# Parameters turned on TensorE, three scale chains, W2 and b2 centred, z's squares on ScalarE

## The diff under test

Small parameters (taps, ema, b1, bo1) are no longer loaded with one element per partition: they are loaded as 14 contiguous rows, transposed once on TensorE (`rows_turn`) and copied to columns (`rows_keep`). The ema row, Wo2, bo2, gamma and beta are now loaded by SyncE's queue, W1 ahead of the last pair of tiles of x. ScalarE does one small gelu behind its loads. The scale of W1 no longer waits for W2: the chains of taps, W1 and W2 are separate, and W1's split is in two parts (router and ninth expert first). The first batch's statistics come in spans of 2, 3 and 3 tiles instead of 4 and 4. The rows of W2 and b2 are centred (`w2_mean`, `w2_high`), so that z's mean is that of xn's part alone and known early (`zmean`); `z_stats` and `bn_aggr` on VectorE make way for `z_square`, a Square with a sum on ScalarE. In the last group each tile has its own variance, gamma and the closing multiply-add are done on VectorE, and GpSimd adds beta to the gated output. `unit` of batch 0 goes to GpSimd. The order of the steps on every engine comes from a new table of explicit turns (it has no entry for a step that is 0), and the stores have turns of their own.

```diff
+TURNS = dict(
+    rows_turn=(2,),
+    rows_keep=(12,),
+    tap_max=(14,),
+    tap_turn=(4,),
...
+    row_stats=(1, 2, 4, 5, 6, 7, 21, 22, 30, 31, 32, 36, 39, 42, 44, 63, 97, 98, 99, 101, 102, 104, 109, 110, 121,
+        131, 132, 160, 173, 175, 180, 181),
+    variance=(3, 9, 26, 0, 0, 65, 0, 0, 120, 0, 0, 188),
...
+        at += [(turn, name, args) for turn, args in zip(TURNS[name], instances(name, batches, groups, counts)) if turn]
...
+        spans = (slice(0, 2), slice(2, 5), slice(5, NT))
+
+        def span_of(t):
+
+            return next(h for h, rows in enumerate(spans) if t < rows.stop)
+
         def normed_together(n, h):
 
+            if n == 0:
+                return spans[h]
+            return slice(0, NT) if h == len(spans) - 1 else None
+
+        def span_no(n, h):
+
+            return n + len(spans) if n else h + 1
...
-        small_loads = [
-            (kmix[:, :, k], mix_k[:, k * P:(k + 1) * P].rearrange("j p -> p j")) for k in range(KD)
-        ] + [
+        row_loads = [
+            (rows[0:6, :], mix_k.rearrange("j (k p) -> (j k) p", p=P)),
+            (rows[6:8, :], ema.rearrange("(k p) -> k p", p=P)),
+            (rows[8:12, :], b1[0:2 * NJ, :].rearrange("(j a) m -> j (a m)", a=2)),
+            (rows[12:13, 0:M], b1[E - 1:E, :]),
+            (rows[13:14, M:2 * M], bo1.rearrange("(o m) -> o m", o=1)),
+        ]
+        knob_loads = [
             (knobs[:, 0:1], log_tau.partition_broadcast(P)),
             (knobs[:, 1:2], log_blend.partition_broadcast(P)),
             (knobs[:, 2:3], logit_seq.partition_broadcast(P)),
-            (ema_row[:, :], ema.partition_broadcast(P)),
-            (ema_col[:, :], ema.rearrange("(k p) -> p k", p=P)),
         ]
-        w1_loads = []
-        for k in range(KD):
-            w1_loads += [
-                (w1s[:, k, 0:EM].rearrange("p (e m) -> p e m", e=E),
-                 W1[:, k * P:(k + 1) * P, :].rearrange("e p m -> p e m")),
-                (w1s[:, k, EM:EM + M], Wo1[k * P:(k + 1) * P, :]),
-            ]
+        w1_loads = [
+            (w1s[:, k, 0:EM].rearrange("p (e m) -> p e m", e=E),
+             W1[:, k * P:(k + 1) * P, :].rearrange("e p m -> p e m")) for k in range(KD)
+        ] + [(w1s[:, :, EM:EM + M], Wo1.rearrange("(k p) m -> p k m", p=P))]
         w2_loads = [
...
         def _(sp):
             xv = x.rearrange("b (t p) d -> b p t d", p=P)
             for i in range(NT // 2):
+                if i == NT // 2 - 1:
+                    for dst, src in w1_loads:
+                        sp.dma_start(dst, src).then_inc(w1_loaded, 16)
                 sp.dma_start(x_sb[:, 0, 2 * i:2 * i + 2], xv[0, :, 2 * i:2 * i + 2]).then_inc(x0_loaded[i], 16)
-            for dst, src in w1_loads:
-                sp.dma_start(dst, src).then_inc(w1_loaded, 16)
+            sp.dma_start(ema_row[:, :], ema.partition_broadcast(P)).then_inc(ema_loaded, 16)
+            for dst, src in router_loads:
+                sp.dma_start(dst, src).then_inc(router_loaded, 16)
             for n in range(1, B):
                 sp.dma_start(x_sb[:, n], xv[n]).then_inc(x_loaded[n - 1], 16)
+                if n == 1:
+                    for dst, src in affine_loads:
+                        sp.dma_start(dst, src).then_inc(affine_loaded, 16)
...
+            def unit(n, t):
+                if n == 0:
+                    if t % GT == 0:
+                        pool.wait_ge(rn_ready, half_no(n, t // GT))
+                    pool.wait_ge(gelu_done, t + 1)
+                    need(pool, tu_done, t - 3)
+                    nc.gpsimd.tensor_scalar(unit_st[:, t % 4], out_sb[:, n, t], rnorm[:, n % 2, t:t + 1], None,
+                                            ALU.mult).then_inc(unit0_ready, 1)
...
+            def z_invert(G, i):
+                g, t = G % NG, z_span(G, i)
+                if t:
+                    pool.wait_ge(zve_ready, z_no(G, i))
+                    nc.gpsimd.tensor_tensor(zr[:, g, t], zve[:, g, t], mhalf[:, t], ALU.pow).then_inc(zr_ready, 1)
 
...
             def plus_beta(G, i):
+                b, g = divmod(G, NG)
+                t, Y = g * GT + i, GT * G + i
+                if G == LAST_G:
+                    pool.wait_ge(gated, Y + 1)
+                    nc.gpsimd.tensor_tensor(out_sb[:, b, t], out_sb[:, b, t], bet[:, :], ALU.add).then_inc(beta_in, 1)
...
-            for dst, src in small_loads:
-                act.dma_start(dst, src, allow_slow_non_contiguous=True).then_inc(small_loaded, 16)
             act.wait_ge(padded, 1)
+            for dst, src in row_loads:
+                act.dma_start(dst, src).then_inc(rows_loaded, 16)
+            for dst, src in knob_loads:
+                act.dma_start(dst, src).then_inc(knobs_loaded, 16)
             for dst, src in w2_loads:
-                act.dma_start(dst, src, allow_slow_non_contiguous=True).then_inc(w2_loaded, 16)
-
-            def w1_high():
-                act.wait_ge(scales_ready, 1)
+                act.dma_start(dst, src).then_inc(w2_loaded, 16)
+            act.wait_ge(blank, 1)
+            nc.scalar.activation(junk[:, 0, 0:1], mhalf[:, 0:1], ACT.Gelu_apprx_tanh)
+
+            def w1_high_a():
+                act.wait_ge(w1_scaled, 1)
                 nc.scalar.activation(w1h[:, :, EM:EM + M], w1s[:, :, EM:EM + M], ACT.Copy, scale=sc[:, 7:8])
-                nc.scalar.activation(w1h[:, :, 0:EM], w1s[:, :, 0:EM], ACT.Copy, scale=sc[:, 3:4]).then_inc(w1_split, 1)
+                nc.scalar.activation(w1h[:, :, EM - M:EM], w1s[:, :, EM - M:EM], ACT.Copy,
+                                     scale=sc[:, 3:4]).then_inc(w1_split, 1)
+
+            def w1_high_b():
+                act.wait_ge(w1_scaled, 1)
+                nc.scalar.activation(w1h[:, :, 0:EM - M], w1s[:, :, 0:EM - M], ACT.Copy,
+                                     scale=sc[:, 3:4]).then_inc(w1_split, 1)
+
+            def w2_mean():
+                act.wait_ge(w2_loaded, 16 * len(w2_loads))
+                for j in range(NJ + 2):
+                    row = w2s[:, j, :] if j <= NJ else b2s[:, :]
+                    if j >= 2:
+                        act.wait_ge(w2_means, j - 1)
+                    nc.scalar.activation(wide[:, j % 2], row, ACT.Copy, scale=-1.0 / D,
+                                         accum_out=nmean[:, j:j + 1]).then_inc(w2_means, 1)
 
             def w2_high():
                 act.wait_ge(scales_ready, 1)
-                nc.scalar.activation(w2h[:, :, :], w2s[:, :, :], ACT.Copy, scale=sc[:, 10:11])
-                nc.scalar.activation(b2h[:, :], b2s[:, :], ACT.Copy, scale=sc[:, 12:13])
-
-                nc.scalar.activation(w2s[:, :, :], w2s[:, :, :], ACT.Copy, scale=sc[:, 10:11])
-                nc.scalar.activation(b2s[:, :], b2s[:, :], ACT.Copy, scale=sc[:, 12:13]).then_inc(w2_split, 1)
+                for j in range(NJ + 1):
+                    nc.scalar.activation(w2s[:, j, :], w2s[:, j, :], ACT.Identity, bias=nmean[:, j:j + 1],
+                                         scale=sc[:, 10:11])
+                nc.scalar.activation(b2s[:, :], b2s[:, :], ACT.Identity, bias=nmean[:, NJ + 1:NJ + 2],
+                                     scale=sc[:, 12:13]).then_inc(w2_centred, 1)
+                act.wait_ge(w2_centred, 1)
+                nc.scalar.copy(w2h[:, :, :], w2s[:, :, :])
+                nc.scalar.copy(b2h[:, :], b2s[:, :]).then_inc(w2_split, 1)
...
+            def z_square(G, i):
+                b, g = divmod(G, NG)
+                Y = GT * G + i
+                t = g * GT + i
+                act.wait_ge(z_done, Y + 1)
+                if G >= NG and i == 0:
+                    act.wait_ge(zve_ready, z_no(G - NG, GT - 1))
+                need(act, zss_ready, Y - 1)
+                nc.scalar.activation(wide[:, Y % 2], z[:, g, i], ACT.Square, bias=zmean[:, b, t:t + 1],
+                                     accum_out=zss[:, g, i:i + 1]).then_inc(zss_ready, 1)
...
+            def rows_keep():
+                dve.wait_ge(rows_turned, 1)
+                nc.vector.tensor_copy(cols[:, :], yP[:, 0:14]).then_inc(rows_kept, 1)
...
+            def w1_max():
+                dve.wait_ge(rows_kept, 1)
+                nc.vector.tensor_reduce(amax[:, 3:4], b1s, AX.X, ALU.max, apply_absolute_value=True)
                 dve.wait_ge(w1_loaded, 16 * len(w1_loads))
-                nc.vector.tensor_reduce(amax[:, 1:2], w1s[:, :, 0:EM], AX.XY, ALU.max, apply_absolute_value=True)
                 nc.vector.tensor_reduce(amax[:, 2:3], w1s[:, :, EM:EM + M], AX.XY, ALU.max, apply_absolute_value=True)
-                dve.wait_ge(w2_loaded, 16 * len(w2_loads))
-                nc.vector.tensor_reduce(amax[:, 3:4], w2s[:, :, :], AX.XY, ALU.max, apply_absolute_value=True)
-                nc.vector.tensor_reduce(amax[:, 4:5], b1s[:, :], AX.X, ALU.max, apply_absolute_value=True)
-                nc.vector.tensor_reduce(amax[:, 5:6], b2s[:, :], AX.X, ALU.max,
```

(202 more changed lines are left out.)

244 lines of the change are left out of this document (184 added, 60 removed).

## What the kernel has to compute

```python
xn = (x - mean(x)) / sqrt(var(x) + 1e-5)            # over the last axis

# branch 1
o = gelu(xn); u = o / max(norm(o), 1e-12)
ema_sim = u @ ema_norm
seq_sim = max over s < t of (u_t . u_s); the first row takes ema_sim
gate = 1 - alpha + alpha * exp(-tau * (w * seq_sim + (1 - w) * ema_sim))
attn = o * gate

# branch 2
xm = k0 * xn[s-1] + k1 * xn[s] + k2 * xn[s+1]
idx = argmax(tanh(xm @ Wo1 + bo1) @ Wo2 + bo2)      # 9 scores
col = (xm @ W1[idx] + b1[idx]) @ W2[idx] + b2[idx]
z = xn + col
ffn = (z - mean(z)) * rsqrt(var(z) + 1e-5) * gamma + beta

out = x + attn + ffn
```

## The kernel as it stood

| what | before |
|---|---|
| time, median of 3 | 259.86 us |
| profiled execution, time / span | 259.12 us / 257.2 us |
| TensorE busy | 196.2 us (76%) |
| VectorE busy | 215.3 us (84%) |
| ScalarE busy | 137.8 us (54%) |
| GpSimd busy | 156.2 us (61%) |
| granted TensorE clock, mean | 0.973 |
| HBM read / written | 11.17 / 4.46 MB |

### One profiled run, no edit

One profiled execution on the slowest core, in us unless ns is written; L12 is line 12 of the kernel. 1 busy time (PEld: TensorE's weight loads), 2 busy tenths in 40 slices (PEclk: granted clock), 3 DMA queues, 4 the chain that ended last, 5 costly groups with the idle time before them and its releaser, 6 DMA issues.

```text
span 257.2 us, 4385 instructions
## 1 busy us (share of the span) xinstructions
PE 196.2 (76%) x1368; PEld 124.5 (48%) x1368; DVE 215.3 (84%) x563; ACT 137.8 (54%) x335; POOL 156.2 (61%) x174
## 2 busy tenths in 40 slices
PE   0215524998997977999699998799999799995520
PEld 0102211654564655666466675374667466564310
DVE  2634989579979896989899899999978999988755
ACT  0059922487857585793776366675954612503020
POOL 4322310267265433966966959559797794997932
PEclk9999999799999999999999999999999999998895
DMA  5897000040040040003001300130075013121022
GB/s 159 206 321 233 6 0 0 8 102 1 5 96 0 1 105 4 3 16 95 0 0 30 80 0 3 33 77 3 0 210 196 1 53 94 34 94 41 1 83 82
DMA packets 20955, 15.92 MB, mean 62 GB/s; under 512 B 6322, under 2 KB 20932, under 8 KB 20932
## 3 DMA queue, kind: packets, MB, share of 16 engines
q1 hardware_dynamic: 17360, 14.55, 20.3%
q10 hardware_dynamic: 3572, 1.08, 1.8%
HBM read 11.17 MB, written 4.46 MB: 61 GB/s over the span
## 4 chain that ended last, share of the span: by engine, by line
PE 36%; DVE 25%; DMA 11%; issue 9%; ACT 8%; ACTq 5%; SPq 3%; POOL 2%; DVEq 0%
PE hP L1182 11%; DMA mask<-onehots 8%; PE simP L1163 8%; ACTq L648 4%; DMA onehots<-ohT 3%; SPq L514 3%; PE yP L1224 3%; PE yP L1223 3%; PE yP L1222 3%; DVE smax L937 2%; DVE hm L1005 2%; DVE z L1021 2%; PE shortP L1198 2%; PE shortP L1139 2%; DVE out_sb L1057 2%
## 5 line engine op out<-in xcount | busy, mean ns | idle before, releaser
L1163 PE MATMUL simP<-uT 128*128 128x512 f16 (+3 forms) x288 | 56.8, 332 | 0.7 <-DVE smax L937 0.7
L606 POOL TENSOR_TENSOR hl<-hm,hh 128x512 f16<-128x512 f32 x32 | 39.1, 1222 | 25.5 <-ACT hh L744 25.5
L1182 PE MATMUL hP<-xmT,w1h 128*128 128x512 f16 x160 | 41.9, 385 | 5.8 <-issue 2.5
L1163 PEld LDWEIGHTS simP<-uT 128*128 128x128 f16 x288 | 25.9, 99 | 20.1 <-issue 2.9
L1224 PE MATMUL yP<-w2l,hh 128*128 128x256 f16 x128 | 35.5, 277 | 0.0
L1223 PE MATMUL yP<-w2h,hl 128*128 128x256 f16 x128 | 35.5, 277 | 0.0
L1222 PE MATMUL yP<-w2h,hh 128*128 128x256 f16 x128 | 35.5, 277 | 0.0
L749 ACT ACTIVATE z<-z,zb,zr 128x256 f32<-128x256 f32 x32 | 17.7, 593 | 25.2 <-DVE zb L1041 25.2
L595 POOL TENSOR_TENSOR xmT<-mixt,xmT 128x512 f16<-128x512 f32 x16 | 21.4, 1339 | 12.0 <-ACT xmT L715 11.8
L1131 PE MATMUL shortP<-ident,xn_st 128*128 128x128 f32 x64 | 14.0, 316 | 17.2 <-DVE xn_st L897 16.7
L937 DVE TENSOR_REDUCE smax<-simP 128x1 f32<-128x512 f32 (+3 forms) x48 | 26.1, 544 | 1.0 <-PE simP L1163 1.0
(11 more groups left out here) (156 smaller groups left out, 443.7 us busy)
## 6 DMA issues: line engine op xcount, KB each, us to landing
mask_sb<-onehots SPq DMA_DIRECT2D x16, 256.0 KB, 3.9
out<-out_sb SPq DMA_DIRECT2D x14, 256.0 KB, 2.2
x_sb<-in_L_attn_x SPq DMA_DIRECT2D x3, 1024.0 KB, 13.5
x_sb<-in_L_attn_x SPq DMA_DIRECT2D x4, 256.0 KB, 4.2
w1s<-in_L_ffn_W SPq DMA_DIRECT2D x2, 288.0 KB, 7.1
w2s<-in_L_ffn_W ACTq DMA_DIRECT2D x1, 512.0 KB
mask<-onehots SPq DMA_DIRECT2D x8, 64.0 KB, 3.8
tB<-onehots SPq DMA_DIRECT2D x16, 32.0 KB, 1.8
```

The costliest lines, as they stand in the source:

```text
L606: nc.gpsimd.tensor_tensor(hl[:, g, q - 1], hm[:, m % 4], hh[:, g, q - 1], ALU.subtract).then_inc(lo_done, 1)
L1163: last = mm(bank[:, 0:w], u[:, i * KD + k, t * P:(t + 1) * P], u[:, j * KD + k, lo * P:hi * P], start=(n == 0), stop=(n == len(terms) - 1))
L1182: last = mm(hP[H % 2][:, :], (w1h, w1l)[i][:, k, cols], xmT[:, b % 2, j * KD + k, g * GW:(g + 1) * GW], start=(n == 0), stop=(n == len(ter ...
```

## Timing with the edit

New time over old: 0.9357, so faster.

The changed kernel takes 242.93 us (median of 4 runs, 242.19 to 243.59), the kernel before 259.62 us beside it: a ratio of 0.9357, 95% interval 0.9318 to 0.9396, so 16.7 us less. The profiled execution took 243.03 us, its span is 241.3 us.

A forecast was written before the change was run, and what follows sets the result against it. It took the kernel to be bound by the chain to the first hidden product up to 42.66 us, then by nearly full TensorE and VectorE. Sum: 259.9 - 8 - 5 - 1.5 = 245.4, said as 246 us, range 237 to 254.

The forecast's parts named there:

- the start: Up to the first hidden product: earlier ScalarE loads and gelu, W1's scale freed from W2's maximum; 8 us less.
- the end: Last window: variance by tile and fewer passes behind the last z shorten the chain; 1.5 us less.
- the middle: Matmuls up to the last window: VectorE loses about 15.5 us of z's statistics, TensorE limits the gain; 5 us less.
- the loads' part: Before the first gelu: fewer, contiguous loads on ScalarE, table loaded behind them; first gelu about 5 us earlier.
- The term of the scales: Before the first hidden product: W1's scale not behind W2's maximum, router's part split first; 3 us more.
- The cap: Matmuls up to the last window: TensorE's free time allows at most about 19 us; a quarter to a third taken.
- The way to the slower side: Over 8 groups: ScalarE's squares and GpSimd's products delay copies for TensorE about 2 us each; 262 us, slower 0.04.

## Review

### Why the prediction was right, and which of its terms were not

The prediction was 246 us, a range of 237 to 254, and faster at 0.92; measured are 242.9 us. The direction and the range hold, but all three terms were mis-sized: the start by 4.9 us and the end by 1.0 us too small, the middle by 4.5 us too large. That start and middle cancel, and that the sum (245.4 us) lands 2.5 us from the measured time, is luck.

**The main cause is the start.** The first hidden product begins at 29.8 us instead of 42.7, 12.9 of the 15.9 us by which the span fell. With the parameter loads and the joined scale chain both put back, that product came 10.4 us later and the kernel took 253.4 us, 10.4 us more (give or take 1.5). What follows the product was about as long in both: 210.8 us then, 211.5 in the changed kernel. So nothing downstream absorbs that lead. The other 2.5 of the 12.9 us stayed when both parts were put back, and no single cause was shown for them.

**Start, forecast 8 us, 12.9 by the profile.** The mechanism was right, and so was the size of the loads' part: it was put at 5 us, and the loads put back alone cost 4.5 us, give or take 1.4 (the first gelu of the whole change came 7.2 us earlier, at 9.59 instead of 16.81). The term of the scales was too small. Separating W1's scale from W2's was put at 3 us: joined again alone it cost 7.1 us, give or take 1.6, as the first hidden product came 5.1 us later (34.9 us) and the middle grew by 1.5 us. Part of that price is the place of the steps: the joined chain stood where the new order has W2's maximum, which VectorE took at 23.91 us in that run, although ScalarE read W2 from 14.85 us on. The forecast counted W2's maximum and the last scalar steps; in the fixed orders W1's split on ScalarE, its low half on VectorE and the router's product on TensorE all queue behind it, and ScalarE stood 4.82 us for that product.

**Middle, forecast 5 us, 0.5 by the profile.** This is the step that failed. It took VectorE to be relieved by 15.5 us of statistics and TensorE's free time to cap what that brings. The cap was named correctly: between the first hidden product and the last z TensorE was busy 184.4 of 203.0 us before and 186.2 of 202.5 after. But the share of it that would be won was a guess, and VectorE was not relieved there: it was busy 181.9 us in this stretch before and 181.9 after, and over the whole span its busy time fell by 7.6 us, not by 15.5. Ahead of the first hidden product it was busy 5.6 us less than before, so work of the start now stands in the middle (all 32 of the instructions that write `uT`, before 26 of them). With z's statistics alone put back on VectorE that stretch took 205.9 us and the whole kernel 3.1 us more (give or take 1.7), so the move itself, with 11.3 us less work for VectorE in the stretch, is worth about 3 us. With the loads, the joined scales and the statistics all put back the stretch was again 205.9 us, 2.9 us more than in the kernel before with the statistics on the same engine, and VectorE was busy 190.6 us there against 181.9: what else was rearranged gave VectorE 8.8 us more in the middle, and the stretch lost about what the statistics gave. That comparison rests on single profiles, and such stretches scatter (204.5 us when only the loads were changed in the kernel before), so its size is rough, and which piece of the rearrangement costs it stays open. One wait that belongs to the new order can be seen; the longest of the kernel before between 75 and 220 us was 2.1 us. In the changed kernel TensorE waits 3.9 us from 118 us on for VectorE:

```profile
122.28 0.29 PE L1349 MATMUL simP<-uT 128*128 128x128 f16 x1 [3.94 <-DVE uT L1072]
```

VectorE first goes through the five small steps behind the similarity maximum. They take 3.0 us (0.68, 0.21, 0.82, 1.09 and 0.23), where the same five lines take 1.0 us at their shortest (0.15, 0.21, 0.22, 0.23 and 0.23); GpSimd was busy 3.6 of the 4 us. The windows around it:

```profile
118.00:120.00 2.00, 0.35 (x2) 0.00 (x0) 1.90 (x5) 0.08 (x1) 2.00 (x3) 1.00 0.13 47
120.00:122.00 2.00, 0.00 (x0) 0.00 (x0) 1.96 (x4) 0.07 (x1) 1.63 (x2) 0.65 0.25 85
122.00:124.00 2.00, 1.72 (x13) 1.47 (x14) 2.00 (x5) 1.24 (x3) 2.00 (x2) 0.50 0.00 0
124.00:126.00 2.00, 2.00 (x11) 1.81 (x10) 2.00 (x2) 1.14 (x4) 2.00 (x2) 0.50 0.00 0
126.00:128.00 2.00, 2.00 (x14) 1.51 (x13) 2.00 (x4) 2.00 (x6) 0.13 (x1) 0.65 0.01 4
```

They (length, PE, PEld, DVE, ACT, POOL busy, PEclk, DMA share, GB/s) show TensorE with 0.35 us of work from 118 to 122 us and its granted clock at 0.50, the lower level of 1.2 GHz, from 122 to 126. Matmuls are slower behind the wait: a product of the expert step took 420 ns up to 127 us and 270 ns from 127.5 us on. The length of the middle does not show that cost: with the loads alone put back TensorE had the same wait of 3.9 us and was busy 184.4 us instead of 186.2, at a mean clock of 0.99 instead of 0.97, and the middle took 202.6 us, as long as the 202.5 here.

**End, forecast 1.5 us, 2.5 by the profile.** From the start of the last z to the end 11.5 us became 9.0, as each tile closes by itself. The statistics on ScalarE cost 0.7 us of it: with them on VectorE it was 8.3 us.

**The way to the slower side did not come.** ScalarE's squares and GpSimd's eight products were to delay copies that TensorE needs by 2 us a group. That would be 16 us in all. From 150 to 220 us TensorE was busy 69.99 of 70 us, and over the whole middle its waits for ScalarE sum to 3.1 us.

**What is left.** The three undone parts account for 14.0 of the 16.7 us, give or take 3.3. The other 2.7 us are within that interval, and the new order of the steps, the spans of the first statistics, the earlier W1 and the closing by tiles were not undone one by one.
